# The first row's gate transposition four pieces later, and first-tile scores over 128 keys in place of 256

## What was changed

In the first row's list `G`, `GW`, `GS0` go behind the second scores `S1`. On TensorE the order `P01 S0 G P06 P02 S1 Q2` becomes `P01 S0 P06 P02 S1 G Q2`. On VectorE the copy of the gates goes behind `FL1 FL3 FL4 I0 S1`. In every row the matmuls of the first tile of scores have 128 moving columns in place of 256.

```diff
 FIRST = """
-B4 P01 C3 B5 FH1 S0 FH3 G FL1 B6 FL3 GW GS0 FH4 E0 P06 FL4 B8 XL+ P02 I0 GS1 Z0 S1 GS2 TP0 E1 BL7 I1 Q2 Z1 BL8 W0 S2
+B4 P01 C3 B5 FH1 S0 FH3 FL1 B6 FL3 FH4 E0 P06 FL4 B8 XL+ P02 I0 Z0 S1 G GW GS0 GS1 GS2 TP0 E1 BL7 I1 Q2 Z1 BL8 W0 S2
...
                 for b in range(banks):
-                    ks = slice(b * n, b * n + max(n, 256))
+                    ks = slice(b * n, b * n + n)
                     start = 512 - n if banks == 2 and b == 0 else 0
-                    ins = three(ps[:, BANKS["S", r, i][0] + b, start:start + max(n, 256)],
+                    ins = three(ps[:, BANKS["S", r, i][0] + b, start:start + n],
                                 [(q_hi[:, c, qs], q_lo[:, c, qs],
                                   xt_hi[:, r % 2, c, ks], xt_lo[:, r % 2, c, ks]) for c in range(DC)])
```

## The program it belongs to

```python
xn = _layernorm(x)
q, k, v = xn @ Wq, xn @ Wk, xn @ Wv
scores = where(causal, q @ k.T / sqrt(256), -inf)
attn = softmax(scores) @ v
sel_probs = sigmoid(xn @ expert_sel.T)            # 16 experts
sel_val, sel_index = top_k(sel_probs, 4)
sel_val = sel_val / clip(sel_val.sum(-1), 1e-9) * route_scale
ffn = sum over the chosen e of sel_val[e] * (relu(xn @ keys[e]) @ values[e])
out = x + attn + ffn
```

## The kernel as it stood

| | before |
|---|---|
| time, median of 3 (lowest, highest) | 1319.25 us (1317.33, 1320.14) |
| the profiled execution's own time | 1319.47 us |
| its span | 1317.6 us |
| TensorE busy | 1293.5 us, 98% |
| VectorE busy | 1160.7 us, 88% |
| ScalarE busy | 699.7 us, 53% |
| chain that ended last | PE 92%, DVE 3%, DMA 2%, SPq 1%, issue 1% |

### Its profile

One profiled execution on the slowest core, in us unless ns is written; L12 is line 12 of the kernel. 1 busy time (PEld: TensorE's weight loads), 2 busy tenths in 40 slices (PEclk: granted clock), 3 DMA queues, 4 the chain that ended last, 5 costly groups with the idle time before them and its releaser, 6 DMA issues.

```text
span 1317.6 us, 24171 instructions
## 1 busy us (share of the span) xinstructions
PE 1293.5 (98%) x8491; PEld 1194.9 (91%) x8491; DVE 1160.7 (88%) x2596; ACT 699.7 (53%) x1424; POOL 228.0 (17%) x177
## 2 busy tenths in 40 slices
PE   5899999999999999999999999999999999999998
PEld 4798999999999999999999999999999999999998
DVE  7898998989889898998989989899898989989765
ACT  5464554645555465554545546455564645546453
POOL 4211111112111111212111111121211111121011
PEclk9899999999999999999999999999999999999999
DMA  3556646455564656645656465565646566455444
GB/s 124 163 163 195 190 141 211 149 190 188 186 189 136 202 176 196 190 147 188 183 179 191 142 202 157 190 188 174 193 139 203 169 205 192 145 186 176 143 151 150
DMA packets 192089, 230.09 MB, mean 175 GB/s; under 512 B 40672, under 2 KB 141024, under 8 KB 191968
## 3 DMA queue, kind: packets, MB, share of 16 engines
q1 hardware_dynamic: 153072, 179.25, 44.6%
q10 hardware_dynamic: 38896, 49.29, 11.2%
HBM read 157.17 MB, written 71.30 MB: 173 GB/s over the span
## 4 chain that ended last, share of the span: by engine, by line
PE 92%; DVE 3%; DMA 2%; SPq 1%; issue 1%; ACT 0%; ACTq 0%; POOL 0%; DVEq 0%
PE ps L1003 9%; PE ps L1005 9%; PE ps L1004 9%; PE ps_acc L1152 9%; PE ps_acc L1154 9%; PE ps_acc L1150 9%; PE ps L1127 8%; PE ps L1128 8%; PE ps L1129 7%; PE ps_acc L1084 5%; PE ps_acc L1086 5%; PE ps_acc L1085 5%; DMA prob<-square_scratch 1%; SPq L461 1%; DMA square_scratch<-prob 0%
## 5 line engine op out<-in xcount | busy, mean ns | idle before, releaser
L573 POOL TENSOR_TENSOR h_lo<-hid,h_hi 128x512 fp32r<-128x512 f32 x128 | 178.5, 1394 | 958.1 <-ACT h_hi L587 958.1
L1154 PE MATMUL ps_acc<-dn_hi,h_lo 128*128 128x256 f32 x1024 | 289.5, 283 | 0.0
L1152 PE MATMUL ps_acc<-dn_lo,h_hi 128*128 128x256 f32 x1024 | 289.4, 283 | 0.0
L1150 PE MATMUL ps_acc<-dn_hi,h_hi 128*128 128x256 f32 x1024 | 289.0, 282 | 0.0
L587 ACT ACTIVATE h_hi<-hid 128x512 fp32r<-128x512 f32 x256 | 160.8, 629 | 137.9 <-DVE hid L877 81.7
L1150 PEld LDWEIGHTS ps_acc<-dn_hi,h_hi 128*128 128x128 f32 x1024 | 195.2, 191 | 7.7 <-issue 0.5
L1152 PEld LDWEIGHTS ps_acc<-dn_lo,h_hi 128*128 128x128 f32 x1024 | 195.5, 191 | 6.3
L1154 PEld LDWEIGHTS ps_acc<-dn_hi,h_lo 128*128 128x128 f32 x1024 | 195.5, 191 | 0.0
L1084 PE MATMUL ps_acc<-v_hi,pt_hi 128*128 128x256 f32 x576 | 162.8, 283 | 0.7 <-DVE pt_lo L850 0.7
L1086 PE MATMUL ps_acc<-v_hi,pt_lo 128*128 128x256 f32 x576 | 162.7, 282 | 0.0
L1085 PE MATMUL ps_acc<-v_lo,pt_hi 128*128 128x256 f32 x576 | 162.6, 282 | 0.0
(11 more groups left out here) (128 smaller groups left out, 3112.9 us busy)
## 6 DMA issues: line engine op xcount, KB each, us to landing
gates<-gate_scratch SPq DMA_DIRECT2D x512, 128.0 KB, 3.4
xres<-in_x ACTq DMA_DIRECT2D x64, 256.0 KB, 4.2
out<-xres ACTq DMA_DIRECT2D x64, 256.0 KB, 4.6
xp<-in_xs ACTq DMA_DIRECT2D x15, 1024.0 KB, 6.1
square_scratch<-xp SPq DMA_DIRECT2D x30, 512.0 KB, 3.0
xp<-square_scratch SPq DMA_DIRECT2D x30, 512.0 KB, 5.2
square_scratch<-prob SPq DMA_DIRECT2D x16, 512.0 KB, 3.8
prob<-square_scratch SPq DMA_DIRECT2D x16, 512.0 KB, 6.1
```

The lines of the kernel that those rows point to most:

```text
L573: nc.gpsimd.tensor_tensor(h_lo[:, 1], hid[:, 1], h_hi[:, 1].bitcast(F32), ALU.subtract).then_inc(h_low_odd, 1)
L1150: nc.tensor.matmul(to, hi, dn_hi[:, hc], start=opens and t == 0, stop=False, skip_group_check=True)
L1152: nc.tensor.matmul(to, hi, dn_lo[:, hc], start=False, stop=False, skip_group_check=True)
L1154: ins = nc.tensor.matmul(to, lo, dn_hi[:, hc], start=False, stop=closes, skip_group_check=True)
```

## A guess before measuring

TensorE, busy 98% of the span and 92% of the chain of waits, was taken to set the time. The gates at +1.0 us and the scores at -0.5 us gave 1319.8 us, range 1314 to 1331.

## On the chip

About level: a run takes 0.23% more time than it did.

| | before | after |
|---|---|---|
| median, same chips (lowest, highest; runs) | 1318.88 us (1316.87, 1321.17; 21) | 1322.03 us (1320.28, 1324.43; 21) |
| ratio after / before, 95% interval | | 1.0023 [1.0017, 1.0030] |
| profiled execution's own time | 1319.47 us | 1321.40 us |
| its span | 1317.6 us | 1319.6 us |
| TensorE busy | 1293.5 us | 1291.7 us, 98% |

The account below looks back on a forecast made before the run.

Parts of the forecast that it names:

- two rivals in the scores: First-tile scores, 96 matmuls: only columns count, 5.8 us gained; or four passes below 256 columns, 10.4 us lost.
- Gates some 2.7 us later at the store, and near 47.1 us in SBUF: First row: store of the gates moves from 37.34 to about 40.0 us, and gates arrive near 47.1 us.
- 3.5 and 3.5 us: First row's gates: 3.5 us until the loads can start, then about 3.5 us for a load.
- The input load in their way: First row: gates perhaps arrive later than 47.1 us beside the input load; no size given.
- The gating slips by about 1 us: First row: the first gating, at 46.22 us before, which frees the next product's bank, comes about 1 us later.
- a total of +1 us: First row's gates: most of the early gain is lost again, so moving them costs 1 us net.
- the stand of 2 us: First row, at the first gating: TensorE may stand 2 us for the bank that the gating frees.
- Less standing and less half clock early on, worth 1.6 and 3 us: First row, moved transposition: removes some 1.6 us of TensorE standing and perhaps the half clock, about 3 us more.
- most of the early gain is lost again: First row: most of what TensorE gains early is lost at the late gating, leaving +1 us.
- The scores, -0.5 us: First-tile scores, 16 rows: weight loads hold matmul starts 0.11 to 0.12 us apart; worth at most 1 us, -0.5 taken.
- strongest rival: Scores cut below 256 columns: four passes, 0.228 in place of 0.12 us per matmul, +10.4 us, so 1330.5 us.
- 0.06 us each: Scores cut to 128 columns: were only the columns to count, 0.06 us per matmul would give 5.8 us.

## Review

### Why the prediction had the mechanism right and its size too small

The forecast was 1319.8 us, some 0.5 us above the kernel before, and the measured time is 1322.03 us, 3.15 us above it. It was also within the stated range of 1314 to 1331 us, but that is no merit of the sum: the range was as wide as its two rivals in the scores (5.8 us to the fast side, 10.4 to the slow one), and neither came.

All times in the table are counted from the end of the instruction on VectorE that finishes the gates, in one profiled execution of each kernel. "Gates in SBUF" is the landing of the second of the two loads that the first gating needs. The last column is the median against that of the kernel before in the same series.

| kernel | store issued | first load issued | gates in SBUF | first gating starts | first down product starts | time |
|---|---|---|---|---|---|---|
| before | 0.95 | 4.50 | 8.83 | 9.83 | 12.59 | |
| full change | 3.27 | 7.75 | 11.14 | 11.27 | 14.81 | +3.15 us |
| move alone | 3.26 | 7.91 | 11.47 | 11.61 | 15.14 | +2.40 us |
| full change, copy early | 1.74 | 4.38 | 9.81 | 9.95 | 13.08 | +0.86 us |
| behind one product, copy early | 0.95 | 4.58 | 9.25 | 9.39 | 12.14 | -0.09 us |
| cut of the scores alone | 0.80 | 4.65 | 8.99 | 9.13 | 11.87 | -0.94 us |

**The main cause.** VectorE copies the first row's gates later, so their store is issued 2.3 us later and they are in SBUF 2.3 us later. The first gating then waits for them and comes 1.44 us later, and the first down product 2.22 us later. In all five changed kernels the gating starts 0.13 to 0.14 us after the gates have landed. Only in the kernel before did it start 1.0 us after, as VectorE was busy; so 1.0 us of the delay cost nothing. The move alone made the kernel 2.4 us slower (ratio 1.0019, interval 1.0010 to 1.0027), as against 3.15 us for the full change. With TensorE's new order kept and only VectorE's copy of the gates put back ahead, the loss fell to 0.86 us, and its interval reaches no change. So the late copy is most of the loss. The measured time follows the column of the down product in all five (+2.22, +2.55, +0.49, -0.45 and -0.72 us): four lie inside the interval of their run, and the full change's 2.22 just below the lower bound of its own, 2.24 us. The delay is still there at the end: from the finished gates to the end of the span it was 1281.2 us before, 1283.9 with the full change, 1283.6 with the move alone, and 1281.1, 1280.9 and 1280.3 in the other three.

**Gates some 2.7 us later at the store, and near 47.1 us in SBUF: held, with two errors that nearly cancel.** In the trace after, everything up to the gates came some 0.7 us earlier (finished at 35.72 instead of 36.39). On the scale of the trace before the store left at 39.66 us, where the prediction had 40.0, and the gates were in at 47.53. From the issue of the store to the gates in SBUF the prediction counted 3.5 and 3.5 us. It was 7.9, because the gating needs two loads: the second was issued 0.55 us after the first and took 3.8 us before the change.

**The input load in their way: no cost seen.** The prediction left room for it ("perhaps later"). With the 1 MB input load issued 0.9 us ahead of it the store took 4.3 us to land instead of 3.4, and landed 0.2 us behind it, in the full change (4.5 and 0.2 us in the move alone); but the second gate load then took 2.8 us (3.0). In the others the input load was issued 1.8 us behind the store and ahead of the gate loads, and the second of these took 3.8 to 4.9 us. The sum is the same: 7.88 us before, 7.87 after, 8.1 to 8.3 in the other four.

**"The gating slips by about 1 us", and a total of +1 us: too small.** This is the term that was mis-sized. The slip was 1.44 us. To it comes 0.78 us that the sum left out: TensorE stood 2.5 us for the gating, and the granted clock was 0.50 behind it (1.2 of 2.4 GHz), so gating to down product took 3.54 us instead of 2.76. In the two other runs in which the gating waited for the gates and the clock was still 1.00 behind it (the scores alone cut; the transposition behind one product), it took 2.74 and 2.75 us, so it is the half clock that costs the 0.78. The prediction named the stand of 2 us, and did not charge the half clock behind it, although the trace before showed one behind a stand of 3 us. Together 2.22 us in the trace.

**Less standing and less half clock early on, worth 1.6 and 3 us: only the half clock shrank, and nearly all of it was worth nothing.** The prediction took 1.6 us of standing off. The stand of 3.0 us for the transposition went, but 1.6 us for a weight piece and 1.9 us for the bank of the copy came, the second of which the sum did not have. The half clock ahead of the gating, 5.8 us behind the old stand, shrank to 3.4 us (3.8 us with a mean clock of 0.55). But what TensorE wins there it stands again at the gating, as soon as it comes before the gates. With the scores alone cut there was no half clock there at all, TensorE then stood 1.46 us for the gating, and the down product came only 0.72 us earlier. The times of the kernel before show no gain either: in 8 of its 33 timed executions the mean clock over the whole span was 1.00, against 0.997 to 0.999 in the others, and these took 1319.3 us in the median, as all 33 did. The move alone had no half clock ahead of the gating and was 2.4 us slower. With the transposition behind one product and the copy early TensorE stood 2.2 us instead of 3.0, and the time did not move (ratio 0.9997, interval 0.9988 to 1.0006). The prediction said that most of the early gain is lost again; as far as these times can tell, all of it is.

The Trainium skill, in "TensorE: Matmul & The Clock Gate", section "Part 1: The HAM clock gate (the "warmup" mystery)", says that the clock is one of two levels and that the same kernel meets the change at another point from run to run. This case agrees, and the change can also stay away: the granted clock was 0.50 after a stand of 3 us in the profiled kernel before, and 1.00 after one of 3.06 us with only the scores cut.

**The scores, -0.5 us, and no four passes: the distance held, the gain cannot be seen.** The prediction took 0.5 us off for the cut scores, as the weight load ahead of each matmul would hold the distance. Cut to 128 columns the matmuls start 0.11 us apart, against 0.12 with 256. The prediction's strongest rival, four passes over each matmul at 0.228 us and 10.4 us in all, did not happen. (Its 1330.5 us should have been 1330.7 by its own terms; nothing hangs on it.) Nor did 0.06 us each, save for one matmul in each tile. From the tile's first matmul to the piece behind the tile it is the same within 0.01 us in 14 of 16 rows, mostly 0.92 us, as the product there waits for ScalarE's copy of the sum before it; all 16 together win 0.3 us. The cut alone took 1318.34 us, ratio 0.9995 [0.9986, 1.0004]: not to be told from nothing.

The Trainium skill, in "TensorE: Matmul & The Clock Gate", section "LDWEIGHTS (loading the stationary operand)", gives a weight load as its columns over 1.2, which is an estimate of 107 ns for 128. The 0.11 us between two starts agrees with it; the trace lists each of these overlapping weight loads with 0.19 us. No run here took the weight loads away, so that the load sets the distance is argued and not shown.

**What stays open.** The full change is 0.75 us slower than the move alone by the medians, and the intervals (about 2.2 to 4.0 and 1.3 to 3.6 us) overlap; whether there is anything in it isn't known. Whether the 0.86 us with the copy early is real isn't known either. In its trace the gates are in 1.0 us later than before, but the gating starts only 0.12 us later, and another 0.37 us comes between it and the down product, where the granted clock falls to 0.50. Why a half clock follows one stand and not another is open. Each trace is one execution, and the table's differences of some tenths carry no more than that.

### What to carry to other kernels

A stand of the bounding engine (the one that sets the time) is worth removing only if the work behind it isn't held by something that starts at the end of that stand. Here the transposition looked like the victim of a late operand, and was the first link of a chain of about 10 us (copy, store, load, gating) that released the next stand; moving it later to fill the wait pushed the chain back. When a piece that both waits and feeds a DMA round trip is moved, follow its output to the first consumer before counting the time won at its input. Count to the last transfer that the consumer needs, see how long its operand already lay ready, and allow for a half clock behind a new stand.

### What the runs showed of the hardware that was not expected

- fp32r matmuls of 128 columns, each with a weight load of its own, start 0.11 us apart, against 0.12 us for 256: half the columns save about a tenth.
- The half clock behind a stand of 3 us is not certain: the window of 5.8 us behind the transposition had a granted clock of 0.50 in the profiled kernel before and 1.00 with only the scores cut, at stands of 2.98 and 3.06 us.
- A 64 KB store to DRAM and the two 128 KB loads that read it back took 7.9 to 8.3 us from the issue of the store to the landing of the second load in all six traces, whether the 1 MB input load on the other queue was issued 0.9 us ahead of the store or 1.8 us behind it. Only its parts changed: 4.3 us for the store and 2.8 for the second load in the first case, 3.4 and 3.8 in the second (the kernels after and before).
